# Two-layer attention and experts on one core: the q/k splits on another engine, the scatters on other ticks, and expert pairs without a break

**Profile.** How to read it: one execution, slowest core, us unless ns; L and a number is a source line. 1 busy time by engine, 2 the same in 40 slices (tenths; PEclk the granted TensorE clock), 3 DMA queues, 4 the chain that set the end, 5 groups by cost and what they waited for, 6 DMA issues and landing times.

```text
span 2479.1 us, 56587 instructions
## 1 busy us (share of the span) xinstructions
PE 2074.1 (84%) x17665; PEld 1131.1 (46%) x17665; DVE 1581.9 (64%) x4438; ACT 1679.3 (68%) x1933; POOL 1535.1 (62%) x1590
## 2 busy tenths in 40 slices
PE   2887798989898889888889898889899876548887
PEld 1343444444444444444444444444445443236766
DVE  5775577776667677767676777677767555323333
ACT  4236687878677777777777787778778878513332
POOL 3015565757575757575757575757575768637677
PEclk7898999999999999999999999999999999769999
DMA  3643422222222222232323232222221000025553
GB/s 77 106 87 84 116 46 59 53 59 54 58 54 57 57 57 55 50 58 49 63 50 62 51 60 50 52 57 49 55 42 32 11 5 6 5 57 80 81 80 38
DMA packets 145200, 137.87 MB, mean 56 GB/s; under 512 B 24473, under 2 KB 135798, under 8 KB 144816
## 3 DMA queue, kind: packets, MB, share of 16 engines
q1 hardware_dynamic: 119376, 109.87, 21.8%
q0 software_dynamic: 25504, 24.14, 5.7%
HBM read 82.68 MB, written 54.12 MB: 55 GB/s over the span
## 4 chain that ended last, share of the span: by engine, by line
PE 35%; DVE 18%; issue 16%; POOLq 10%; POOL 7%; DVEq 6%; ACT 4%; DMA 2%; SPq 1%; ACTq 0%
PE logits L959 10%; POOLq L788 9%; DVE max_halves L1244 4%; POOL hidden L789 4%; PE ring L1033 3%; POOL out_dram L565 3%; PE ring L1055 2%; PE av_bank L945 2%; PE scores L929 2%; PE scores L932 2%; PE ring L1047 2%; ACT hidden L887 2%; PE logits L468 2%; ACT hidden L885 2%; DVE logit_bias L1419 1%
## 5 line engine op out<-in xcount | busy, mean ns | idle before, releaser
L789 POOL TENSOR_SCALAR hidden<-b_rep,a_cols 128x768 f32<-128x768 f32 x1152 | 1048.5, 910 | 433.8 <-issue 289.3
L885 ACT ACTIVATE hidden<-hidden 128x2304 f32<-128x2304 f32 x384 | 817.1, 2128 | 262.5 <-POOL hidden L789 262.4
L959 PE MATMUL logits<-hidden,w_shifted 128*32 128x384 f32 x6144 | 611.4, 518 | 171.6 <-ACT hidden L887 128.3
L1244 DVE TENSOR_REDUCE max_halves<-ring 128x1 f32<-128x384 f32 (+4 forms) x896 | 471.4, 549 | 244.8 <-PE ring L1033 243.6
L862 ACT ACTIVATE probs<-scores 128x512 f32<-128x512 f32 (+1 forms) x768 | 384.4, 541 | 230.4 <-PE scores L932 229.6
L959 PEld LDWEIGHTS logits<-hidden,w_shifted 128*32 128x32 f32 x6144 | 167.3, 113 | 433.7 <-issue 230.6
L887 ACT ACTIVATE hidden<-b_rep,a_cols 128x768 f32<-128x768 f32 x384 | 357.6, 931 | 0.0
L1033 PE MATMUL ring<-k_max,q_max 112*128 112x384 bf16 (+4 forms) x1024 | 296.6, 320 | 11.9 <-DVE max_halves L1244 6.0
L929 PE MATMUL scores<-bias_q,onehot_k 112*128 112x512 bf16 (+1 forms) x768 | 277.6, 362 | 23.9 <-ACT probs L862 18.4
L932 PE MATMUL scores<-q_parts,k_parts 98*128 98x256 bf16 (+1 forms) x1536 | 279.5, 264 | 0.0
L821 POOL DMA_INDIRECT expert_rows<-rows,slots x192 | 191.4, 997 | 80.5 <-DVE slots L1392 42.8
(11 more groups left out here) (260 smaller groups left out, 2624.7 us busy)
## 6 DMA issues: line engine op xcount, KB each, us to landing
qk_parts<-qk_parts_sb SPq DMA_DIRECT2D x16, 1152.0 KB, 4.3
q_parts<-qk_parts SPq DMA_DIRECT2D x192, 96.0 KB, 3.8
k_parts<-qk_parts SPq DMA_DIRECT2D x192, 96.0 KB, 4.6
q_max<-qk_parts SPq DMA_DIRECT2D x96, 96.0 KB, 3.0
k_max<-qk_parts SPq DMA_DIRECT2D x96, 96.0 KB, 3.7
expert_rows<-clear_row POOLq DMA_DIRECT2D x10, 792.0 KB, 5.4
x_in<-in_x_dram SPq DMA_DIRECT2D x96, 64.0 KB, 2.2
x<-in_x_dram SPq DMA_DIRECT2D x96, 64.0 KB, 2.3
```

Of the source, the lines that this page charges most:

```text
L789: last = g.tensor_scalar(hidden[:, q % SLOTS, o, :], b_rep[:, side], 1.0, a_cols[:, side, a_col(q, o):a_col(q, o) + 1], ALU.mult, ALU.add)
L885: s.activation(hidden[:, t % SLOTS, 0:3, :], hidden[:, t % SLOTS, 0:3, :], ACT.Tanh)
L959: last = mm(logits[32 * g:32 * g + 32, half, 0:HALF], w2_shifted[:, k, :], hidden[:, q % SLOTS, g, HALF * half:HALF * half + HALF], start= ...
L1244: v.tensor_reduce(max_halves[:, h:h + n_, part], bank[:, 0:n_ * keys].rearrange("p (h k) -> p h k", h=n_), AX.X, ALU.max, negate=True).the ...
```

**Starting point.**

| what | value |
|---|---|
| median of 3 runs (lowest, highest) | 2494.8 us (2486.47, 2506.36) |
| the profiled execution | 2480.88 us |
| its span in the trace | 2479.1 us |
| PE busy | 2074.1 us (84%) |
| DVE busy | 1581.9 us (64%) |
| ACT busy | 1679.3 us (68%) |
| POOL busy | 1535.1 us (62%) |

**Computes.**

```python
x = x + attention8(_gn(x))            # 8 heads of 16, position biases, softmax, @ Wo
t = x.reshape(B, 768, 128)
t = t + additive_attention(_ln_t(t))  # w2 . tanh(A_i + B_j + b1) over 16 hidden, softmax, @ v
xf = _ln_t(t).reshape(N, 128)
probs = softmax(xf @ gate_w.T)        # 8 experts
topk_vals, topk_idx = top_k(probs, 2) # weights normed over the two
# each expert takes at most C = 1920 tokens, in order; the rest are dropped
h = gelu(expert_in @ w1 + b1); expert_out = h @ w2 + b2
out = t + sum over the two experts of weight * expert_out
```

**Change tried.** The two further parts of q and k are made by VectorE, at ticks 14 and 16, in three pieces each, and their store moves from tick 15 to 17. A batch's twelve scatters go out one a tick, six at ticks 18 to 23 and six at ticks 0 to 5 of the next pass; in the last passes three or six go before and the others after. The table of rows is cleared once by GpSimd's queue and nine times by ScalarE's, after ScalarE's first tanh of a tick. GpSimd's drains between sums are left out where no "max" stage runs, and the one before the first sum of a tick stays only at ticks 7 to 18. The expert phase loads the first two experts' weights ahead of the last scatters, and a pair's last chunk is finished inside the next pair's loop body, whose first chunk is transposed ahead.

```diff
-SPLIT_AT = (11, 13)
-SEND_FROM = 15
+SPLIT_AT = ((14, 1), (16, 0))
+SEND_FROM, SENDS = 18, 12
-CLEAR_AT = tuple(range(1, 20, 2))
-CLEARS = len(CLEAR_AT)
+CLEAR_AT = tuple(range(1, 19, 2))
+CLEARS = 1 + len(CLEAR_AT)
...
 # GpSimd, sums
-                    if o or 0 < q <= SEND_FROM:
+                    if ps.has("max") and (o or TICKS - SEND_FROM < q <= SEND_FROM):
                         pool.drain()
...
 # GpSimd, body of a pass
-                        if t in SPLIT_AT:
-                            w = SPLIT_AT.index(t)
...
-                            pool.wait_ge(ring_read, ps.number(("pre", ("q", "k")[w], 1)) + 1)
-                            g.tensor_copy(qk_parts[:, w, 1, :], qk_rest[w])
-                            pool.drain()
-                            g.tensor_tensor(qk_parts[:, w, 2, :], qk_rest[w], qk_parts[:, w, 1, :],
-                                            ALU.subtract).then_inc(parts_ready, 1)
...
+                        if t < TICKS - SEND_FROM:
+                            for m in range(SENDS // 2, SENDS) if ps.has("add") else range(SENDS // 4, SENDS):
+                                if m % (TICKS - SEND_FROM) == t:
+                                    send(m)
...
+                        if t >= SEND_FROM:
+                            for m in range(here):
+                                if m * (TICKS - SEND_FROM) // here == t - SEND_FROM:
+                                    send(m)
...
 # VectorE
+            def split(w, k):
+                dve.drain()
+                if k == 0:
+                    v.tensor_copy(qk_parts[:, w, 1, :], qk_rest[w])
+                else:
+                    cols = slice(HALF * (k - 1), HALF * k)
+                    last = v.tensor_tensor(qk_parts[:, w, 2, cols], qk_rest[w][:, cols], qk_parts[:, w, 1, cols],
+                                           ALU.subtract)
+                    if k == 2:
+                        last.then_inc(parts_ready, 1)
...
+                        for w, (at, first) in enumerate(SPLIT_AT):
+                            if ps.has("pre") and t == at and first <= slot < first + 3:
+                                split(w, slot - first)
...
-                                    dve.wait_ge(rows_sent, 16 * CLEARS + c * 192)
+                                    dve.wait_ge(rows_sent, 112 + c * 192)
...
 # expert phase: TensorE (VectorE alike)
-                for n in range(2 * CHUNKS + 1):
-                    if n == 0:
-                        transpose_rows(0)
-                    if n + 1 < 2 * CHUNKS:
-                        transpose_rows(n + 1)
-                    if n < 2 * CHUNKS:
-                        up(n)
-                    if n > 0:
-                        down(n - 1)
+                if not positive(e0):
+                    transpose_rows(pair, e0, 0)
+                for n in range(2 * CHUNKS):
+                    if n + 1 < 2 * CHUNKS or not last_pair:
+                        transpose_rows(pair, e0, n + 1)
+                    up(pair, e0, n)
+                    if n or positive(e0):
+                        down(e0, n - 1)
+                if last_pair:
+                    down(e0, 2 * CHUNKS - 1)
```

More of the change, by code:

```diff
@@ L230, in hybrid_kernel @@
         clear_row = sb("clear_row", [P, ROW])
+        cleared = rows_dram.rearrange("(k a p) c -> k p a c", p=P, k=CLEARS)
+        clear_source = clear_row[:].unsqueeze(1).to_broadcast([P, E * CAP // P // CLEARS, ROW])
         before_lt = sb("before_lt", [P, P], BF16)
@@ L345, in hybrid_kernel @@
         rows_sent = sem("rows_sent")
+        rows_cleared = sem("rows_cleared")
         ring_filled = sem("ring_filled")
@@ L391, in added_before @@
         def added_before(pair, n, r):
-            return pair * (48 * CHUNKS) + 48 * sum(k % 2 == r for k in range(n))
+            return pair * (48 * CHUNKS) + 48 * (sum(k % 2 == r for k in range(n)) if n >= 0 else -(r == 1))
         def expert_pairs(eng, body):
-            body(0, 0)
-            with eng.Fori(1, E // 2) as pair:
-                body(pair, pair * 2)
+            body(0, 0, False)
+            with eng.Fori(1, E // 2 - 1) as pair:
+                body(pair, pair * 2, False)
@@ L401, in expert_loads, with load_weights, load_rows @@
+            body(E // 2 - 1, E - 2, True)
         def expert_loads(sp):
-            sp.wait_ge(rows_sent, 16 * CLEARS + 192 * NB)
-            sp.sem_inc(sp_passed, 1)
-            def body(pair, e0):
+            def load_weights(ex, r):
+                sp.dma_start(up_w[r], ew1[ex, :, :]).then_inc(expert_in[r], 16)
+                sp.dma_start(down_w[r], ew2[ex, :, :].rearrange("(j p) d -> p j d", p=P)).then_inc(expert_in[r], 16)
+            def load_rows(ex, r, i):
+                m = ex * CHUNKS + i
+                n = r * CHUNKS + i
+                if positive(count := m - 2 * CHUNKS + 3):
+                    sp.wait_ge(chunk_ready, count)
+                    sp.sem_inc(sp_passed, 1)
+                sp.dma_start(chunk_rows[n], rows_dram[bass.ds(m * HALF, HALF), :]
+                             .rearrange("(b p) c -> p b c", p=P)).then_inc(rows_in[n], 16)
@@ L407, in body @@
+            sp.wait_ge(av_done, 24 * NB)
+            sp.sem_inc(sp_passed, 1)
+            for r in range(2):
+                load_weights(r, r)
+            sp.wait_ge(rows_sent, 112 + 192 * NB)
+            sp.sem_inc(sp_passed, 1)
+            def body(pair, e0, last):
                 for r in range(2):
                     ex = e0 + r
-                    if positive(count := ex * CHUNKS - CHUNKS):
-                        sp.wait_ge(down_filled, count)
-                        sp.sem_inc(sp_passed, 1)
@@ L413, in body @@
[L413 to L418, removed]
-                    for i in range(CHUNKS):
[L420 to L427, removed]
+                    for i in range(CHUNKS):
+                        load_rows(ex, r, i)
+                        if i == 1:
+                            if positive(count := ex * CHUNKS - CHUNKS):
+                                sp.wait_ge(down_filled, count)
+                                sp.sem_inc(sp_passed, 1)
+                                sp.wait_ge(chunk_ready, count)
+                                sp.sem_inc(sp_passed, 1)
+                            if positive(pair):
+                                load_weights(ex, r)
+                            sp.dma_start(down_b[r], eb2[ex, :].unsqueeze(0).to_broadcast([P, P])).then_inc(expert_in[r], 16)
@@ L434, in expert_products @@
             mm = nc.tensor.matmul
[L436 to L452, removed]
-                    for j in range(4):
[L455 to L470, removed]
-                for n in range(2 * CHUNKS + 1):
-                    if n == 0:
-                        transpose_rows(0)
-                    if n + 1 < 2 * CHUNKS:
-                        transpose_rows(n + 1)
-                    if n < 2 * CHUNKS:
-                        up(n)
-                    if n > 0:
-                        down(n - 1)
@@ new lines, in transpose_rows @@
+            def transpose_rows(pair, e0, n):
+                m = e0 * CHUNKS + n
+                pe.wait_ge(rows_in[n % (2 * CHUNKS)], pair * 16 + 16 * (n // (2 * CHUNKS)) + 16)
+                if positive(count := m):
+                    pe.wait_ge(rowsT_copied, count)
+                for j in range(3):
+                    last = nc.tensor.transpose(av_bank[:, P * j:P * j + P], chunk_rows[n % (2 * CHUNKS)][:, j, 0:P],
+                                               ident[:])
+                last.then_inc(rowsT_filled, 1)
@@ new lines, in up @@
+            def up(pair, e0, n):
+                m, r = e0 * CHUNKS + n, n // CHUNKS
+                if n % CHUNKS == 0:
+                    pe.wait_ge(expert_in[r], pair * 48 + 48)
+                pe.wait_ge(rowsT_copied, m + 1)
+                for j in range(4):
+                    if positive(count := m * 4 - 4 + (j + 1)):
+                        pe.wait_ge(gelu_done, count)
+                    mm(up_banks[j], up_w[r][:, P * j:P * j + P], chunkT[n % 2], start=True, stop=True) \
+                        .then_inc(up_filled, 1)
@@ new lines, in down @@
+            def down(e0, n):
+                m, r = e0 * CHUNKS + n, n // CHUNKS % 2
+                pe.wait_ge(gelu_done, m * 4 + 4)
+                if positive(count := m - 1):
+                    pe.wait_ge(chunk_ready, count)
+                for b_ in range(3):
+                    for j in range(4):
+                        last = mm(logits[:, n % 2, P * b_:P * b_ + P], gelu_out[n % 2][:, j, P * b_:P * b_ + P],
+                                  down_w[r][:, j, :], start=(j == 0), stop=(j == 3))
+                last.then_inc(down_filled, 1)
@@ L482, in expert_products, with body @@
+            def body(pair, e0, last_pair):
+                if not positive(e0):
[8 more added lines that the diff above has]
+                    down(e0, 2 * CHUNKS - 1)
             expert_pairs(pe, body)
```

(108 more changed lines are left out.)

**Predicted.** No one engine limits throughout; the chain changes hands, and GpSimd holds it in two places. Twelve passes at 6 us net (72), expert pairs 9, early weights and undrained sums 4: 2495 - 85 = 2410 us, range 2355 to 2465.

**Outcome.** The kernel now needs 4.5% less time.

The changed kernel takes 2386.2 us (2381.7 to 2391.5, four runs) beside 2498.8 us (2486.5 to 2506.4) of the kernel before: the ratio is 0.9548, with a 95% interval of 0.9509 to 0.9588. Its profiled execution took 2384.8 us, with a span of 2383.0 us; that of the kernel before, with a span of 2479.1 us, was one of its quickest, so the two traces differ by 96.1 us and the medians by 112.6.

A forecast was written before the change was run, and what follows sets the result against it.

The forecast's parts named there:

- the drains left out of the last passes: Last passes: undrained sums, counted together with the early expert weights, give 4 us.
- The k split: GpSimd's 12.05 us wait for VectorE's k remainder delays sums for ScalarE and TensorE: 3.9 us a pass.
- another 1.4 in slow logits: Logits after the k remainder run 2.79 instead of 1.43 us: 1.4 us a pass to gain.
- VectorE's 2.8 us a pass: Deduction a pass: about 2.8 of the 4 us that two splits add to VectorE, an estimate.
- The scatters: Nine ticks with twelve scatters cost GpSimd its lead; one a tick gains 3.5 us a pass.
- a stall of 7.15 us: Chain waiting for sums and tanh from 1218.70 to 1225.85; half, 3.5 us, counted as lost.
- the price of an undisturbed tick: GpSimd's tick with one scatter costs 4.7 us, which hardly eats its full lead.
- 6 were forecast: Net gain a full pass: 3.9 + 1.4 + 3.5 us less about 2.8; 72 us over twelve passes.
- The expert phase: Scatters and landing waits nearly fill a pair; overlapped pairs give about 3 us at each of three boundaries: 9 us.

The follow-up runs named there:

- two other traces with the same full passes: Kernel before with only the clears moved (2471.6 us; twelve passes 1532.4) and with only the expert phase changed (2487.1 us; twelve passes 1536.6).

**Why the prediction was right in sum, and where its steps missed.**

The time fell by 112.6 us in the medians (2498.8 to 2386.2); 85 were forecast, and the range held it. The main cause is work taken off GpSimd in places where TensorE waited for GpSimd's sums: with the q/k splits moved to VectorE alone the kernel took 2444.7 us, about 52 us less, and with the clearing of the table moved alone 2471.6 us, 28 us less. The overlapped expert phase alone, with its early weights, gave 13 us. The forecast had 30 us for the first of these, nothing for the second, 13 for the third (with a little for the drains left out of the last passes), and beside them 42 us from the scatters that do not exist. That its sum came near is in part luck: what it missed and what it counted too much nearly offset each other.

**The k split.** The forecast said that GpSimd's 12 us wait at tick 13 for the remainder of k delays the sums and costs 3.9 us a pass and another 1.4 in slow logits. The place and the mechanism were right: TensorE was busy 10.2 of the 15 us behind VectorE's last head step of that tick, at a granted clock of 0.82 in the mean; with the splits alone moved it was 14.3 at 1.00. Less VectorE's 2.8 us a pass that term made 2.5 x 12 = 30 us. The whole kernel became about 52 us quicker by the ratio of the runs (34 to 69), so the term was too small. The traces say 34.5 us for the twelve full passes beside the trace of the kernel before, a quick execution, and 53 to 57 beside two other traces with the same full passes. VectorE's added work came out near the forecast's 4 us: by the medians in the changed kernel, 0.84 + 2 x 0.68 us for q and 0.56 + 2 x 1.03 us for k, 4.8 us a pass. Whether the wait cost more than 5.3 us or this work less than 2.8 was not separated.

**The scatters.** The forecast said that twelve scatters on nine ticks cost GpSimd its lead over TensorE and that one a tick would give 3.5 us a pass back, 42 us in all. This step failed. With the scatters alone moved (and the drain ahead of a tick's first sum with them) the kernel took 2520.7 us, 21 us more; with the splits moved as well 2444.9, as without the scatters' move (2444.7; the two intervals leave some 25 us either way). For one thing, there was less to gain: the forecast counted half of a stall of 7.15 us as lost, and in that pass TensorE was busy 5.35 us of it. For another, GpSimd is not what TensorE waits for everywhere. With the scatters alone moved TensorE did more between 15 and 30 us behind the head step of tick 13 (14.30 us busy instead of 13.31), but in the next 15 us it waited for VectorE's normalised rows and fell from 12.88 us busy at a clock of 0.97 to 11.45 at 0.80, and GpSimd, with all four slots full, then waited 4.1 to 7.7 us for TensorE. In the changed kernel GpSimd does hold the chain at the end of its row of scatters: a tick with one scatter takes 4.65 us, under TensorE's mean tick of 122.4 / 24 = 5.1, but two of the last ones take 7.7 and 7.9, and seven ticks on end 5.6 in the mean. The stall is then at ticks 4 and 5 instead of 0. The forecast had the price of an undisturbed tick right and took it for the price of each. In full passes the changed kernel gained 3.8 us beside the quick trace of the kernel before and 5.3 to 5.7 beside the two other traces with the same full passes, where 6 were forecast; by the runs of one part that gain is the splits'.

**The clearing.** The forecast did not price it at all: the diff's clears stand only in one pass, and the profile was read in a later one. The run with this part alone took 28 us off (19 to 38 by its interval). On GpSimd's queue a clear shows as an instruction of 1.1 us, but behind the first five GpSimd stood 4.5 to 7.5 us before its next sum, and the interval between two batches there was 120.2 us against 91.1 without. These pauses stand at the first drain behind a clear, and end when its bytes have landed. The Trainium skill, "DMA: Bandwidth & Descriptors", section "SWDGE vs HWDGE vs iDMA", says that a Q7 core of GpSimd computes the descriptors of DMAs issued there in software, and that plain transfers belong on SP's or ScalarE's queue, accumulating and irregular ones on GpSimd's; the 28 us gained agree with it on the queue, and what the descriptors cost no run here shows. Clears left on GpSimd's queue without the drains behind them were not tried.

**The expert phase.** The forecast said that a pair's break of 9.5 us would give only some 3 us, since GpSimd's scatters (30 x 1.85 us) and the waits for landings fill a pair almost whole. That was right: the run with this part alone gained 13 us (3 to 23 by its interval) where the full breaks would have been 28. The size was a little short, 4.4 us at each of three breaks against 3: three pairs, from the first scatter of the first to that of the fourth, went from 197.9 us to 184.6.

**What stays open.** The runs of one part or pair sum to 1.1 + 2.0 + 0.5 = 3.6% of the time, and the whole change gave 4.5%; the intervals of these runs leave about 1% on the difference, so it may be nothing. Putting the clears back into the changed kernel cost some 43 us, give or take 20, which holds the 28; its trace is 31 us longer where they stand and 21 us in later passes that run the same instructions. The length of a full pass goes with TensorE's clock: in the changed kernel three passes with a granted clock of 1.00 over the 120 us behind the head step of tick 13 took 118.8 to 119.4 us, and six with 0.96 or 0.97 took 122.9 to 125.2. Why the clock falls in some passes and not in others was not found. The drains left out of the last passes were not tried by themselves; batch 15's last head step to the first expert product went from 191.0 to 185.2 us with all parts in.

**What to carry to other kernels.**

An engine's share of the span (GpSimd's was 62%) does not say what its work costs; look at where it stands in front of work that others wait for, and there move the work away before spreading it. Read the stages that run once as closely as the loop: one pass of twenty held a quarter of this gain. When a burst of work is spread over more ticks, price the whole row with its pauses and not one tick of it: 4.65 us against TensorE's 5.1 looked safe, and seven such ticks took 5.6 in the mean. And ask what the engine that is fed will wait for next, since with the scatters alone moved that was VectorE. A drain behind a DMA on the same queue deserves a look of its own.

**What the runs showed that was not expected.**

A drain on GpSimd waits for the DMA that GpSimd issued before it. In the kernel before, the clears land 5.3 to 8.6 us after their start; for nine of the ten, GpSimd's first instruction behind a drain starts 0.2 us after that landing (the tenth waits longer for VectorE), while an instruction with no drain ahead starts at once. The scatters land 2.3 us after their start in the median and up to 4.5; in 130 of the 134 cases in which two sums follow a scatter, the second, behind a drain, starts 0.15 to 0.3 us after the landing. So a long pause in this trace is a late landing. In the last passes of the changed kernel, where the drains are left out, scatters and sums follow each other without a pause, and a tick with a scatter takes 3.9 us instead of 4.65:

```profile
1880.22 1.00 POOL L814 DMA_INDIRECT expert_rows<-rows,slots  x1 [0.17 <-issue]
1881.26 2.66 POOL L803 TENSOR_SCALAR hidden<-b_rep,a_cols 128x768 f32<-128x768 f32 x3
1884.09 1.00 POOL L814 DMA_INDIRECT expert_rows<-rows,slots  x1 [0.17 <-issue]
```

The trace of the changed kernel does not show when its scatters land, so for its pauses of 3.6 and 3.8 us this is an inference; the DMA engines' share is 0.79 in the 15 us that hold both and 0.36 in the 15 us ahead.

Idle spells of TensorE are paid for twice. In one full pass, the 15 us behind the last head step of tick 13 had 10.06 us of TensorE work at a granted clock of 0.77, with 78 matmuls done; with the spell gone, 124 matmuls took 13.64 us at 1.00.
